# Turning the second half of fc2 on VectorE from block loads, in a four-layer kernel for one core

**Profile.** One profiled execution on the slowest core, in us unless ns is written; L12 is line 12 of the kernel. 1 busy time (PEld: TensorE's weight loads), 2 busy tenths in 40 slices (PEclk: granted clock), 3 DMA queues, 4 the chain that ended last, 5 costly groups with the idle time before them and its releaser, 6 DMA issues.

```text
span 229.6 us, 3356 instructions
## 1 busy us (share of the span) xinstructions
PE 224.2 (98%) x1118; PEld 186.7 (81%) x1118; DVE 143.6 (63%) x237; ACT 110.0 (48%) x180; POOL 39.4 (17%) x43
## 2 busy tenths in 40 slices
PE   7999999999999999999999999999999999999993
PEld 7998878878888897788898888888888878789993
DVE  1667779998757959967679945444644492235222
ACT  2637975696464665248485523264466352222220
POOL 2939003121004440500001000000044430000000
PEclk9999999999999999999999999999999999999999
DMA  5499764346447311462050022000500002304102
GB/s 140 112 311 146 101 98 116 70 63 94 74 75 125 49 17 17 62 81 35 3 91 1 0 40 45 11 0 0 92 2 0 0 0 43 46 6 69 25 0 91
DMA packets 73031, 13.49 MB, mean 59 GB/s; under 512 B 69022, under 2 KB 72438, under 8 KB 73014
## 3 DMA queue, kind: packets, MB, share of 16 engines
q1 hardware_dynamic: 72006, 12.21, 30.8%
q0 software_dynamic: 480, 0.53, 1.4%
q10 hardware_dynamic: 528, 0.52, 0.7%
HBM read 10.11 MB, written 2.10 MB: 53 GB/s over the span
## 4 chain that ended last, share of the span: by engine, by line
PE 87%; DVE 5%; issue 3%; ACT 3%; DVEq 0%; POOL 0%; POOLq 0%
PE hid_ps L754 12%; PE hid_ps L756 12%; PE hid_ps L755 12%; PE acc L754 11%; PE acc L755 10%; PE acc L756 10%; PE pairs L759 2%; PE acc L763 1%; PE acc L976 1%; PE acc L975 1%; PE acc L974 1%; PE pairs L905 1%; PE pairs L838 1%; PE pairs L843 1%; DVE res L1390 1%
## 5 line engine op out<-in xcount | busy, mean ns | idle before, releaser
L1168 ACT ACTIVATE hid_hi<-hid_ps 128x512 fp32r<-128x512 f32 x32 | 19.1, 597 | 55.9 <-PE hid_ps L756 55.9
L1364 DVE SCALAR_TENSOR_TENSOR hid_lo<-hid_ps,hid_hi 128x512 fp32r<-128x512 f32 x32 | 21.9, 684 | 31.7 <-ACT hid_hi L1168 31.7
L1163 ACT ACTIVATE hid_hi<-hid_ps,bias 128x512 fp32r<-128x512 f32 x32 | 22.0, 689 | 33.8 <-PE hid_ps L756 33.6
L1182 DVE TENSOR_TENSOR hid_lo<-hid,hid_hi 128x512 fp32r<-128x512 f32 x32 | 22.2, 692 | 12.1 <-ACT hid L1166 12.0
L754 PE MATMUL hid_ps<-res_hi,wi_hi 128*128 128x512 f32 x64 | 25.6, 400 | 0.2
L754 PE MATMUL acc<-hid_hi,fc_hi 128*128 128x512 f32 x64 | 25.6, 401 | 0.0
L754 PE MATMUL hid_ps<-res_hi,fc_hi 128*128 128x512 f32 x64 | 25.6, 400 | 0.0
L756 PE MATMUL hid_ps<-res_hi,fc_lo 128*128 128x512 f32 x64 | 25.4, 397 | 0.0
L755 PE MATMUL acc<-hid_lo,fc_hi 128*128 128x512 f32 x64 | 25.4, 396 | 0.0
L755 PE MATMUL hid_ps<-res_lo,fc_hi 128*128 128x512 f32 x64 | 25.4, 396 | 0.0
L755 PE MATMUL hid_ps<-res_lo,wi_hi 128*128 128x512 f32 x64 | 25.3, 396 | 0.0
(11 more groups left out here) (199 smaller groups left out, 445.4 us busy)
## 6 DMA issues: line engine op xcount, KB each, us to landing
out_dram<-out_tok SPq DMA_DIRECT2D x24, 64.0 KB, 2.0
raw<-in_L_cond_fc_w_dram SPq DMA_DIRECT2D x2, 512.0 KB, 7.3
raw<-in_L_cond_wi_dram SPq DMA_DIRECT2D x16, 64.0 KB, 2.4
raw<-in_L_cond_wo_dram SPq DMA_DIRECT2D x32, 32.0 KB, 2.0
x_tok<-in_x_dram SPq DMA_DIRECT2D x16, 64.0 KB, 2.4
x_tok<-x_tok SPq DMA_DIRECT2D x32, 32.0 KB, 2.0
x_tok<-in_x_dram ACTq DMA_DIRECT2D x1, 512.0 KB, 3.5
raw<-in_L_cond_weight_dram SPq DMA_DIRECT2D x2, 256.0 KB, 3.6
```

What stands on the lines that cost most here:

```text
L1163: fn(dst, hid_ps[:, arg % 2], ACT.Gelu, bias=bias_fc1(j)).then_inc(hid_hi_s, 1)
L1168: fn(dst, hid_ps[:, arg % 2], ACT.Relu).then_inc(hid_hi_s, 1)
L1182: return v.tensor_tensor(lo, whole, hi.bitcast(F32), ALU.subtract)
L1364: v.scalar_tensor_tensor(out=hid_lo[:, s], in0=hid_ps[:, arg % 2], scalar=0.0, in1=hid_hi[:, s].bitcast(F32), op0=ALU.max, op1=ALU.subtrac ...
```

**Timings so far.**

| what | before |
|---|---|
| median of 3 runs | 231.35 us |
| the profiled execution: its time, its span | 231.26 us, 229.6 us |
| TensorE matmuls busy | 224.2 us, 98% of the span |
| VectorE, ScalarE, GpSimd busy | 143.6, 110.0, 39.4 us |
| window 34 to 38 us: TensorE, VectorE busy | 3.66, 3.67 us |
| window 38 to 60 us: TensorE, VectorE, ScalarE busy | 22.00, 20.89, 15.87 us |
| window 60 to 225 us: TensorE busy | 164.76 us |
| granted clock of TensorE, 0 to 225 us | 1.00 |
| block loads of the expert's rows, second batch | 32 DMAs of 8 KB |

**Task.**

```python
x = x + (x @ W0[subj].T + b0[subj])
h = relu(x @ W1[lang] + b1[lang])                     # 256 -> 64
x = x + layernorm(x + h @ W2[lang] + b2[lang]) * gamma[lang] + beta[lang]
h = gelu(x @ fc1_w.T + fc1_b)                         # 256 -> 1024
x = x + concat(h @ fc2_w.T + fc2_b,                   # 192 shared outputs
               h @ experts_w[e].T + experts_b[e])     # 64 outputs of the batch's expert
h = relu(x @ wi.T + 2 * (x @ cA.T @ cB.T + x @ eA[subj].T @ eB[subj].T))
x = x + h @ wo.T + 2 * (h @ cA2.T @ cB2.T + h @ eA2[subj].T @ eB2[subj].T)
```

**Modification.** The eight transpositions of fc2_1 on TensorE are gone. SyncE loads fc2_1 in 16 DMAs of blocks (32 rows by 8 x 32 columns each) instead of 2, VectorE turns them in place (`fc2_turn`, step 1), and ScalarE and VectorE take the high and low part from there. h1's steps stand between that transposition and the low part of fc2_1, and ahead of fc1_1's low part. The second batch's expert rows are loaded in 8 DMAs instead of 32. The load of tile 2 moves between those of wo_0 and wi_1, and wo_1 is turned at step 17 instead of 16.

```diff
--- before.py
+++ after.py
@@ -43,7 +43,7 @@
 PHASES = [(2, 0), (2, 1), (3, 0), (2, 2), (3, 1), (2, 3), (3, 2), (3, 3)]
 CHUNKS = 8
 LAG = 2
-WI_WO_AT = (8, "wi_0"), (11, "wo_0"), (14, "wi_1"), (16, "wo_1")
+WI_WO_AT = (8, "wi_0"), (11, "wo_0"), (14, "wi_1"), (17, "wo_1")
 
 
 def make_plan():
@@ -71,18 +71,25 @@
         put(at, "w_lora", (batch, piece))
         put(at + 1, "w_split", (batch, piece))
 
-    put(2, "fc1_turn", fc1_1)
-    for name in ("w_hi", "w_lo"):
-        put(2, name, fc1_1)
-    for at, piece in ((0, fc2_0), (1, fc2_1)):
-        if at == 0:
-            put(at, "x2", 0)
+    put(0, "x2", 0)
+    for at, piece in ((0, fc2_0),):
         for name in ("w_plain", "w_hi", "w_lo"):
             put(at, name, piece)
     for batch, at in ((0, (5, 4, 6, 6, 8)), (1, (27, 27, 28, 29, 30))):
         for n, name in enumerate(("lora_t", "lora_a", "lora_a_lo", "lora_b", "lora_b_lo")):
             put(at[n], name, batch)
-    for at, name in ((1, "l1a"), (1, "h1"), (1, "h1_sum"), (2, "h1_hi"), (2, "h1_lo"), (2, "l0"), (2, "x1_copy"), (3, "l1b"), (3, "s"), (3, "stats"),
+    put(1, "l1a", 1)
+    put(1, "h1", 1)
+    put(1, "fc2_turn", fc2_1)
+    put(1, "h1_sum", 1)
+    put(1, "w_hi", fc2_1)
+    put(2, "w_lo", fc2_1)
+    put(2, "fc1_turn", fc1_1)
+    for name in ("h1_hi", "h1_lo"):
+        put(2, name, 1)
+    for name in ("w_hi", "w_lo"):
+        put(2, name, fc1_1)
+    for at, name in ((2, "l0"), (2, "x1_copy"), (3, "l1b"), (3, "s"), (3, "stats"),
                      (4, "centre"), (4, "x2_tok"), (6, "ln_out"), (6, "x2_hi"), (7, "x2_lo"), (7, "x2")):
         put(at, name, 1)
     for at, piece in WI_WO_AT:
@@ -160,12 +167,7 @@
             free = PLAN.index(("w_hi" if arg in BY_POOL else "w_lo", arg))
         else:
             free = PLAN.index((RELEASED_BY.get(name, name) if stage != ("l1a", 0) else "h1", arg))
-        if at < FIRST_UP:
-            area = PROLOGUE_AREA[stage]
-        elif stage == ("w_plain", (0, "fc2_1")):
-            area = 3
-        else:
-            area = min((0, 1), key=lambda a: last[a][1])
+        area = PROLOGUE_AREA[stage] if at < FIRST_UP else min((0, 1), key=lambda a: last[a][1])
         assert area not in last or last[area][1] < at, (stage, last[area])
         areas[stage] = (area, last[area][0] if area in last else None)
         last[area] = stage, free
@@ -180,7 +182,8 @@
 PIECE_NO = {arg: n for n, arg in enumerate(PIECES)}
 PLAIN = [arg for name, arg in PLAN if name == "w_hi"]
 BLOCKS = [arg for name, arg in PLAN if name == "blocks_turn"]
-FC1_LATE = (0, "fc1_1")
+FC1_LATE, FC2_LATE = (0, "fc1_1"), (0, "fc2_1")
+FROM_RAW = FC1_LATE, FC2_LATE
 
 TURNED = [arg for name, arg in PLAN if name == "w_turn"]
 MERGED = [arg for name, arg in PLAN if name == "w_lora"]
@@ -309,6 +312,7 @@
         turned = sem("turned")
         blocks_loaded = [sem(f"blocks_loaded_{piece}") for _, piece in BLOCKS]
         fc1_loaded, fc1_turned = sem("fc1_loaded"), sem("fc1_turned")
+        fc2_loaded, fc2_turned = sem("fc2_loaded"), sem("fc2_turned")
         blocks_turned, blocks_diag = sem("blocks_turned"), sem("blocks_diag")
         summed = sem("summed")
         merged_hi, merged_lo = sem("merged_hi"), sem("merged_lo")
@@ -422,7 +426,7 @@
             return chunk.rearrange("p (i q c) -> p i q c", q=QUARTERS, c=BLOCK)
 
         w0_blocks, ex_blocks = (raw[:, SLOT[(1, "w0")], n * K * D:(n + 1) * K * D] for n in (1, 0))
-        BLOCK_LOADS = {"w0": 16 * K * QUARTERS, "fc2_1": 16 * CHUNKS * QUARTERS}
+        BLOCK_LOADS = {"w0": 16 * K * QUARTERS, "fc2_1": 16 * QUARTERS * (D - SHARED) // BLOCK}
 
 
         def x_turned(t, k):
@@ -606,9 +610,10 @@
                 if old:
 
                     sp.wait_ge(pair_full, PAIR_NO[("w_plain", old)] + 1)
-                if SLOT[PIECES[n]] == SLOT[FC1_LATE]:
-
-                    sp.wait_ge(plain_lo, BY_DVE.index(FC1_LATE) + 1)
+                for late in FROM_RAW:
+                    if SLOT[PIECES[n]] == SLOT[late] and b == 0 and n >= PIECE_NO[(0, "wi_0")]:
+
+                        sp.wait_ge(plain_lo, BY_DVE.index(late) + 1)
                 what, _, half = name.partition("_")
                 if name == "w0":
                     load_w0(b)
@@ -648,11 +653,12 @@
             def load_expert_blocks(b):
 
                 sp.wait_ge(pair_full, PAIR_NO[("w_fold", b)] + 1)
-                source = ex_w[bass.ds(expert[b], 1)].rearrange("a (b r) (k a2 c) -> k a2 r (a b) c", r=BLOCK, k=CHUNKS, c=BLOCK)
-                parts = ex_blocks.rearrange("p (k b c) -> p k b c", k=CHUNKS, c=BLOCK)
-                for k in range(CHUNKS):
+                own = ex_w[bass.ds(expert[b], 1)].rearrange("a p h -> (a p) h")
+                parts = ex_blocks.rearrange("p (j n c) -> p j n c", j=CHUNKS, c=BLOCK)
+                for n in range((D - SHARED) // BLOCK):
                     for a in range(QUARTERS):
-                        sp.dma_start(parts[a * BLOCK:(a + 1) * BLOCK, k], source[k, a]).then_inc(blocks_loaded[1], 16)
+                        rows = own[n * BLOCK:(n + 1) * BLOCK, :].rearrange("r (j a c) -> a r j c", a=QUARTERS, c=BLOCK)
+                        sp.dma_start(parts[a * BLOCK:(a + 1) * BLOCK, :, n], rows[a]).then_inc(blocks_loaded[1], 16)
 
             def load_lora(b):
                 if b:
@@ -689,7 +695,14 @@
             sp.wait_ge(exp_loaded, 16)
             expert = [sp.value_load(idx[0:1, 2 * B + b:2 * B + b + 1], min_val=0, max_val=ex_w.shape[0] - 1)
                       for b in range(B)]
-            load_piece(PIECE_NO[(0, "fc2_1")])
+            parts = raw[:, SLOT[FC2_LATE]].rearrange("p (j b c) -> p j b c", j=CHUNKS, c=BLOCK)
+            sp.wait_ge(pair_full, PAIR_NO[("w_plain", (0, "w0"))] + 1)
+            for b in range(QUARTERS):
+                own = ex_w[bass.ds(expert[0], 1)].rearrange("a p h -> (a p) h")
+                rows = fc2_w[P + b * BLOCK:P + (b + 1) * BLOCK, :] if P + b * BLOCK < SHARED else own[P + b * BLOCK - SHARED:P + (b + 1) * BLOCK - SHARED, :]
+                for a in range(QUARTERS):
+                    sp.dma_start(parts[a * BLOCK:(a + 1) * BLOCK, :, b],
+                                 rows.rearrange("r (j a c) -> a r j c", a=QUARTERS, c=BLOCK)[a]).then_inc(fc2_loaded, 16)
             load_lora(0)
             load_piece(PIECE_NO[(0, "wi_0")])
 
@@ -708,7 +721,9 @@
             shared_bias_loads(sp, rest_loaded[1], bias_raw[1], 0)
             expert_bias_load(sp, expert[1], 1)
             load_w0_blocks(1)
-            for piece in ("wo_0", "wi_1", "wo_1"):
+            load_piece(PIECE_NO[(0, "wo_0")])
+            load_x(2)
+            for piece in ("wi_1", "wo_1"):
                 load_piece(PIECE_NO[(0, piece)])
 
             for stage in PLAN:
@@ -716,8 +731,8 @@
                 if stage == ("w_lo", (1, "w0")):
                     load_expert_blocks(1)
                     load_lora(1)
-                elif name == "ln_out" and arg + 2 < TILES:
-                    load_x(arg + 2)
+                elif stage == ("ln_out", 1):
+                    load_x(3)
                 elif stage == ("x2_tok", 3):
 
                     sp.wait_ge(x2_tok_full, BLK * arg)
@@ -1053,8 +1068,8 @@
                             dst, source = fc2_hi[:, :, SHARED:D], ex_blocks.rearrange("p (j n) -> p j n", j=CHUNKS)
                         fn(dst, source, ACT.Copy).then_inc(plain_hi, 1)
                         continue
-                    if arg == FC1_LATE:
-                        act.wait_ge(fc1_turned, 1)
+                    if arg in FROM_RAW:
+                        act.wait_ge(fc1_turned if arg == FC1_LATE else fc2_turned, 1)
                         source = raw[:, SLOT[arg]]
                     else:
                         act.wait_ge(pair_full, PAIR_NO[("w_plain", arg)] + 1)
@@ -1201,6 +1216,9 @@
                         dve.wait_ge(res_full, K * phase_of[(3, arg)] + k + 1)
                         v.transpose(out_tok[:].rearrange("p i d -> p (i d)")[:, k * TOKENS:(k + 1) * TOKENS],
                                     res[:, arg % RES_SLOTS, k]).then_inc(out_turned, 1)
+                elif name == "fc2_turn":
+                    dve.wait_ge(fc2_loaded, 16 * QUARTERS * QUARTERS)
+                    v.transpose(raw[:, SLOT[arg]], raw[:, SLOT[arg]]).then_inc(fc2_turned, 1)
                 elif name == "fc1_turn":
                     dve.wait_ge(fc1_loaded, 16 * K * QUARTERS)
                     v.transpose(raw[:, SLOT[arg]], raw[:, SLOT[arg]]).then_inc(fc1_turned, 1)
@@ -1222,7 +1240,7 @@
                         subtract_high(fc2_lo[:, :, SHARED:D], ex_blocks.rearrange("p (j n) -> p j n", j=CHUNKS),
                                       fc2_hi[:, :, SHARED:D]).then_inc(plain_lo, 1)
                 elif name == "w_lo" and arg in BY_DVE:
-                    source = raw[:, SLOT[arg]] if arg == FC1_LATE else pair(("w_plain", arg))
+                    source = raw[:, SLOT[arg]] if arg in FROM_RAW else pair(("w_plain", arg))
```

**Estimate beforehand.** TensorE was taken to bound the kernel, busy in all 22.00 us from 38 to 60 us and nearly to the end. 0.87 + 0.45 - 0.35 - 0.1 was written as 0.9 to 1.0 us gained: 230.4 us, range 229.9 to 231.4.

**After the run.** Change in run time: +1.1%.

The changed kernel takes 234.09 us (median of 6 executions, 232.53 to 234.95), the kernel before 231.33 us (6 executions, 231.19 to 231.61): the ratio is 1.0107, with a 95% interval of 1.0079 to 1.0135. The change makes the kernel slower by 2.8 us. The six executions differ more than those before. Three have a mean granted clock of 0.990 or 0.991 and take 234.58, 234.68 and 234.95 us; three have 0.997 to 0.999 and take 232.53, 232.94 and 233.59 us. The profiled one (234.58 us, span 232.9 us) is of the first kind.

A forecast was written before the change was run, and what follows sets the result against it.

The forecast's parts named there:

- the eight transpositions: TensorE, fc2's second half: eight transpositions leave its stream, which held the chain for 0.87 us; counted as gain.
- the wait for h1's low part: TensorE: its 0.45 us wait should vanish, as h1's low part goes ahead of fc1's on VectorE.
- a new wait for fc2's low part: TensorE: fc2's low part is ready near 30.4 us but wanted near 30.0, a loss of 0.3 to 0.4 us.
- 0.1 further on: Where tile 1 enters the second layer: VectorE about 0.6 us earlier, TensorE about 1.2, which may cost 0.1 us more.
- Up to 7 us later: SyncE's stream: 2 issues become 16, eight such took 4.16 us, so all that follows starts up to 7 us later.
- I expect TensorE's distance from VectorE to swallow most of that.: VectorE may wait 1 to 2 us at w0's blocks and again at wi and wo; TensorE should mostly not lose it.
- The way to the other side that was named: Late loads hold VectorE at three or four turns, 2 us each; TensorE waits some 2 us; 232.3 us; slower 0.12.
- VectorE's added 1.24 us of transposition: VectorE, before fc2's low part: one more transposition of 1.24 us, counted against the gain on TensorE.

**Why the prediction was wrong.**

The forecast was 230.4 us, 0.9 to 1.0 us faster, in a range of 229.9 to 231.4; measured were 234.09 us against 231.33. The main cause is the order and the lateness of SyncE's loads. fc2's second half (fc2_1) in sixteen block loads puts the loads that SyncE issues behind them 7.6 to 7.7 us later. For wi_1, the second half of wi, it is 13.1 us, as tile 2's load was moved ahead of it (4.2 us) and wo_0's issues were slower (1.2 us). VectorE stands 3.97 us at the turn of wi_1, so tile 2's low part is late, TensorE idles 1.68 us and then works 3.4 us at half clock (this is the profiled execution; three of six have its mean clock). With only the loads of tile 2 and wi_1 exchanged the kernel took 231.32 us against 231.34; with the sixteen loads replaced by two, which leaves fc2_1's features in the wrong places, it took 230.61 us.

- **The gain on TensorE: right in kind, a little large.** Forecast were 0.87 us for the eight transpositions, 0.45 for the wait for h1's low part, less 0.3 to 0.4 for a new wait for fc2's low part and 0.1 further on. These terms add up to 0.87 us, not to the 0.9 to 1.0 written behind them. The new wait measured 0.58 us and the 0.1 did not come: 0.87 + 0.45 - 0.58 = 0.74, and at the fifth of the 64 hidden chunks the kernel was 0.75 us ahead. With two plain loads for fc2_1, 0.7 us of it reached the end.
- **SyncE's delay: right in size, in part by luck.** "Up to 7 us later", for fourteen issues more, was 7.6. But one block load of fc2 took 0.66 us to issue and one of the expert 0.75 us, where the forecast had taken the 0.52 us of wi's loads (4.16 us for eight). So the sixteen held SyncE 10.3 us longer than the two had, and it came to 7.6 only because the small loads right behind them took 2.7 us less than before.
- **The step that failed: "I expect TensorE's distance from VectorE to swallow most of that."** Three of VectorE's turns of late pieces became waits. For the first two (w0's blocks 1.51 us, wo_0 2.91 us) the sentence held: TensorE lost nothing against the kernel before from 53.5 to 69.4 us, where both waits lie. For the third, wi_1's 3.97 us, it did not: TensorE lost 3.55 us there, 1.84 by the wait and 1.71 by the clock, for which the forecast's sum has no term. The delay was taken as one constant shift, and each later load was not set against its own slack in the new order. Before, wi_1's issues ended at 57.5 us and its turn began at 68.67; with the 2.3 us to landing that is a slack of some 9 us. The 7.7 us fit in, as the kernel with tile 2 behind wi_1 showed (wi_1 turned at 68.95 us without a wait). The 13.1 us did not: the last load was issued by 70.9 us and landed by 72.7, while VectorE wanted it at 68.7. Tile 2 had no slack at all (VectorE had waited 1.51 us for it before), which is why it could not stay behind wo_1 either: with the sixteen loads put into the kernel before, and tile 2 left there, VectorE waited 7.76 us for it and the kernel took 240.77 us.
- **Not foreseen: the second batch's bias rows.** They are issued in the same stream, 7.7 us later, and TensorE itself waits for them: 0.28 us in the changed kernel, 0.89 us with the two loads exchanged and 0.77 us with filler matmuls put into TensorE's later wait, though all three have the same instructions up to there, so the size varies between executions. With the two loads exchanged, 1.01 us were lost between the fifth and the tenth hidden chunk, and the gain was used up.
- **Not foreseen: the clock.** In the profiled execution the granted clock fell from 1.00 to 0.50 (from 2.4 to 1.2 GHz) behind the idle 1.68 us, and matmuls took 0.63 us instead of 0.39. That cost 1.7 us; with the gap filled by seven matmuls whose result is overwritten the clock stayed whole, the loss there was 1.89 instead of 3.55 us, and the kernel took 233.25 us. This agrees with the Trainium skill, "TensorE: Matmul & The Clock Gate", section "What's actually happening", by which the gate's default is 1.2 GHz and activity releases it. That 1.68 us of idle time can be enough for the fall is what this trace shows.
- **The way to the other side that was named** had the right mechanism: VectorE held in order at late turns, and TensorE waiting for low parts. Its price of 232.3 us was that of a wait of 2 us with no change of the clock; the three executions with a mean clock of 0.997 or more took 232.53 to 233.59 us.

That VectorE's added 1.24 us of transposition was the cost is excluded: with the same work on it and two plain loads the kernel was faster than before, and with the block loads and none of that work it took 240.77 us.

The eight loads instead of 32 for the second batch's expert rows shortened that stretch of SyncE's stream (5.93 us for the eight, where the 32 had taken 16.81), but it stands behind all that was late, so it could give nothing back.

What stays open: why a block load of fc2_1 takes longer to issue than one of wi or wo. It may be its shape or the traffic of GpSimd's loads at the same time; neither was tried. Open too is why half of the executions of the changed kernel kept a whole clock, as only one of the six was profiled.

**What to carry to other kernels.**

A queue of loads is a resource with an order. Before adding issues to it, write down for each later load when it lands and when it is wanted, in the order of the new stream, moved loads included, and look first at those for which something waits already. Here VectorE, which isn't the bottleneck, absorbed waits of 1.5 and 2.9 us, and of the next, 4.0 us, it passed 1.7 on to TensorE, because it works in order and the wanted result stood behind the late one.

The work taken off the busiest engine could pay its own length (here 0.87 us, and 0.75 with the waits that went and came); the idle gap of 1.68 us that late loads opened cost 3.55 us, twice its length, as the clock fell behind it.

**What the runs showed of the hardware.**

- Issue time on SyncE doesn't follow the bytes. A block load of fc2_1, 32 partitions with 8 pieces of 128 bytes for each (32 KB), took 0.66 to 0.75 us to issue on average of eight, and 0.84 us in one group of eight in another kernel's execution. wi's blocks of 64 KB (16 pieces) took 0.52 us, wo's of 32 KB (8 pieces, but landing side by side in the partition, where fc2_1's land apart) about 0.5 us. SyncE was nearly solidly issuing from 12 to 83 us, while the DMA engines were busy by 0.27 to 0.82 in the windows from 20 to 50 us. The Trainium skill, "Perfetto Trace Analysis", section "What 'DMA-bound' means", counts a solid row of an issuing engine as one of the ways of being DMA-bound, apart from the DMA engines; this trace agrees for the stretch up to tile 2's first product, and SPq has 25% of the whole chain.
- A gap of 1.68 us in a TensorE that had been busy for tens of microseconds was followed by 3.4 us at 1.2 GHz in the profiled execution, and two of the other five have the same mean clock of 0.990 or 0.991. In the profiled execution of the kernel before with only fc2_1's loads made into sixteen, the clock fell within a gap of 5.57 us (0.63 in the window from 80 to 82 us) and was still 0.50 in that from 84 to 86 us, where TensorE worked again; behind a gap of 1.44 us near the start it was 0.50 in the window from 10 to 12 us. Waits of 0.58 and 0.89 us, with the two loads exchanged, were followed by no fall.
